# Ten places on TensorE's order get 48 more products that nobody reads

## The chip, the cores and the metric

The kernel runs on one core of a Trainium2 chip. Its time is the device time of one execution in microseconds. Three runs of the kernel before took 400.60, 401.48 and 406.06 us; the median is 401.48 us. The profiled execution is a fourth one, of 399.15 us. Besides TensorE (PE, its weight loads PEld) the core has VectorE (DVE), ScalarE (ACT), GpSimd (POOL) and the queue that issues most DMAs (SP). [...]

## The reference

Four stages follow each other for each token of `x` (128 sequences of 64 tokens, 128 features), and each adds to `x`. Between the stages `_layernorm` normalizes over the features.

```python
x = x + _L0_xattn_ref(_layernorm(x, axis=-1), ctx_1024, ctx_1024, ...)   # A: gated attention, 4 heads
x = x + _L0_ffn_ref(_layernorm(x, axis=-1), ...)                         # B: fp8 rounding, one product, bias
x = x + _L1_xattn_ref(ctx_1024, _layernorm(x, axis=-1), ...)             # C: attention in a window of 4 positions
x = x + _L1_ffn_ref(_layernorm(x, axis=-1), ...)                         # D: r * (relu(k)**2 @ W_v), x mixed with the token before
```

Stage A multiplies scores by a decay made of gates, divides by a normalizer and normalizes each head. Stage B rounds to float8 and multiplies by a weight. Stage C finds a position for each token by a tanh and a sigmoid, takes scores at the positions next to it and sums the context with them. Stage D is a gated feed-forward layer. None of this is changed.

## The kernel before, in words

The 8,192 tokens are cut in 16 groups (g = 0 to 15) of four tiles of 128 tokens (TPG = 4). Each stage of a group is a row of small steps on the five engines. A step is a Python function with the group as its argument: on TensorE `q_transposes(g)`, `gate_products(g)`, `scores_01(g)`, `heads_0(g)`, `ffn(g)`, `window_scores(g)`, `x4_transposes(g)`, `value(g)` and others; on VectorE `h_norm(g)`, `h_apply(g)` (it writes `h_n`, L1157), `d_mix(g)` (L1301), `d_gate(g)` (L1310), `c_add(g)` (it adds into `x_all`, L1274).

The order of the steps on each engine is written out by hand as one long list of calls for each engine. An engine runs its list in order and never passes a step that waits. A step waits on semaphores for its operands, and on TensorE also for its PSUM bank: `read_out[b]` holds what has to have read bank b before it may be written again, and `wait_read_out(b)` waits for that. Banks 0 and 1 hold transposes, gates and scores, banks 2 and 3 the decay (`decay_0`, `decay_1`, which wait for `h_n` of an earlier group) and then the heads, bank 4 stage B, banks 5 and 6 stage C, bank 7 stage D.

TensorE's list also holds steps whose result nobody reads: `spare_products(b, count)` (L1628 to L1632) waits until bank b is read out and issues `count` products of the bfloat16 identity with itself, repeated to 512 columns, each of which starts and ends its own sum. They change nothing in `read_out`, so the next step that uses bank b waits for what it would have waited for anyway. The list before calls for 142 of them, most in groups 0 to 4 and in the last 80 us; between `window_sum(0)` and `window_scores(12)` there is none.

Of the kernel before, what the change touches and what calls it, by code (L numbers as in the profile page):

```python
# [40 lines left out]
def xattn_ffn_two_layers(  # L41
# [24 lines left out]
    with ExitStack() as stack:  # L66
# [1302 lines left out]
        def _(pe):  # L1369
# [277 lines left out]
            gate_products(7); spare_products(7, 2); gates_transpose(6); spare_products(7, 4); gates_transpose(7)  # L1647
# [3 lines left out]
            c_transposes(0); q_transposes(9); ctx_transposes(9); heads_0(3); heads_1(3); gate_products(9)  # L1651
            x_q_transposes(1); window_scores(0); hidden(0); ffn(1); key_weights(9); decay_1(4); decay_0(4)
            scores_01(4); scores_23(4); decay_1(5); decay_0(5); positions(0); ctx_transposes(10); heads_0(4)
            heads_1(4); q_transposes(10); x_q_transposes(2); gates_transpose(9); c_transposes(1); spare_products(7, 4)
            hidden(1); ffn(2); scores_01(5); scores_23(5); positions(1); key_weights(10); window_scores(1)
            gate_products(10); spare_products(7, 2); x_q_transposes(3); q_transposes(11); gates_transpose(10); ffn(3)
            ctx_transposes(11); c_transposes(2); heads_0(5); heads_1(5); hidden(2); key_weights(11); gate_products(11)
            att_transposes(0); spare_products(7, 1); window_sum(0); positions(2); gates_transpose(11); decay_0(6)
            decay_1(6); scores_01(6); scores_23(6); decay_1(7); decay_0(7); ctx_transposes(12); q_transposes(12)
            heads_0(6); heads_1(6); window_scores(2); gate_products(12); c_transposes(3); key_weights(12)  # L1660
            gates_transpose(12); hidden(3); scores_01(7); scores_23(7); att_transposes(1); decay_1(8)
            ctx_transposes(13); x_q_transposes(4); window_sum(1); positions(3); q_transposes(13); x4_transposes(0)
            heads_0(7); heads_1(7); gate_products(13); ffn(4); key(0); window_scores(3); gates_transpose(13)
            x_q_transposes(5); receptance(0); ffn(5); scores_01(8); scores_23(8); decay_0(8); decay_1(9)
            att_transposes(2); decay_0(9); ctx_transposes(14); window_sum(2); c_transposes(4); heads_0(8); heads_1(8)
            value(0); hidden(4); scores_01(9); scores_23(9); positions(4); x_q_transposes(6); window_scores(4)
            key_weights(13); x4_transposes(1); att_transposes(3); ffn(6); key_weights(14); c_transposes(5)
            ctx_transposes(15); heads_0(9); heads_1(9); q_transposes(14); key(1); gate_products(14); window_sum(3)
            hidden(5); q_transposes(15); gates_transpose(14); receptance(1); positions(5); window_scores(5)
            gate_products(15); decay_0(10); att_transposes(4); x4_transposes(2); scores_01(10); scores_23(10)  # L1670
            x_q_transposes(7); c_transposes(6); decay_1(10); decay_0(11); hidden(6); decay_1(11); key(2)
            key_weights(15); gates_transpose(15); heads_0(10); heads_1(10); value(1); window_sum(4); ffn(7)
            positions(6); receptance(2); x_q_transposes(8); scores_01(11); scores_23(11); att_transposes(5); ffn(8)
            decay_0(12); window_scores(6); decay_1(12); x4_transposes(3); window_sum(5); heads_0(11); heads_1(11)
            c_transposes(7); key(3); hidden(7); value(2); x_q_transposes(9); positions(7); scores_01(12)
            scores_23(12); ffn(9); decay_1(13); receptance(3); window_scores(7); decay_0(13); att_transposes(6)
            x4_transposes(4); heads_0(12); heads_1(12); window_sum(6); c_transposes(8); value(3); scores_01(13)
            scores_23(13); key(4); x_q_transposes(10); hidden(8); receptance(4); positions(8); x4_transposes(5)
            ffn(10); heads_0(13); heads_1(13); value(4); att_transposes(7); window_scores(8); key(5); window_sum(7)
            receptance(5); x_q_transposes(11); c_transposes(9); scores_01(14); scores_23(14); hidden(9); value(5)  # L1680
            ffn(11); decay_1(14); decay_0(14); positions(9); x4_transposes(6); att_transposes(8); window_scores(9)
# [44 lines left out]
```

## Time and profile before

| | |
|---|---|
| profiled execution | 399.15 us, its span 397.4 us |
| PE busy, share of the span | 359.1 us, 90% |
| DVE busy | 309.1 us, 78% |
| ACT busy | 287.3 us, 72% |
| POOL busy | 248.0 us, 62% |
| products of `spare_products` (L1632) | 142, 42.5 us busy |
| mean granted TensorE clock | 0.942 of full |
| chain that ended last | PE 27%, issue 25%, POOL 18%, DVE 15%, ACT 11% |

"Busy" of PE counts a product from its start to its modelled end, so that products that follow each other closely overlap. The granted clock is the share of full speed (2.4 GHz) that the chip gives TensorE; at 0.50 it runs at 1.2 GHz. "Idle before" behind a row of the timeline is how long the engine had stood idle, and the arrow names what ended that.

### The profile page before, as it was taken

How to read it: one execution, taken by the hardware profiler on the slowest of the kernel's cores; microseconds unless marked ns; L12 is line 12 of the kernel's file. 1: busy time of each engine (PE TensorE's matmuls, PEld its weight loads, DVE VectorE, ACT ScalarE, POOL GpSimd, SP SyncE). 2: the span in 40 equal slices, each digit the busy share in tenths (PEclk: the TensorE clock that was granted, in tenths of full speed). 3: DMA queues.
4: the chain of work that ended last, by engine and by line, in shares of the span. 5: the costliest groups of instructions: out<-in, count | busy, mean ns of one | idle time of the engine just before them, and what ended most of it. 6: DMA issues, size and time to landing. Idle time of an engine off the chain costs nothing.

```text
span 397.4 us, 13354 instructions
## 1 busy us (share of the span) xinstructions
PE 359.1 (90%) x4596; PEld 252.6 (64%) x4596; DVE 309.1 (78%) x1311; ACT 287.3 (72%) x707; POOL 248.0 (62%) x354
## 2 busy tenths in 40 slices
PE   5698999788999999999799979799988999999984
PEld 2454554375756678767567767686766876676653
DVE  2668858878897999998999997968496897885530
ACT  0778356387787998989795767658587999979441
POOL 3257133768758777946766976667858568844342
PEclk9889999899989999989999969878599999999999
DMA  7900304030100200000011010001001000001010
GB/s 203 257 12 11 110 11 115 16 110 12 56 15 16 59 3 5 4 3 16 4 30 40 8 33 6 30 0 29 28 2 30 28 2 30 26 22 35 27 54 26
DMA packets 31782, 15.15 MB, mean 38 GB/s; under 512 B 4732, under 2 KB 31715, under 8 KB 31715
## 3 DMA queue, kind: packets, MB, share of 16 engines
q1 hardware_dynamic: 30048, 13.85, 12.8%
q8 instruction: 37, 0.61, 0.6%
q10 hardware_dynamic: 1666, 0.45, 0.5%
q14 instruction: 31, 0.25, 0.2%
HBM read 8.85 MB, written 4.19 MB: 33 GB/s over the span
## 4 chain that ended last, share of the span: by engine, by line
PE 27%; issue 25%; POOL 18%; DVE 15%; ACT 11%; ACTq 1%; DMA 1%; POOLq 1%; DVEq 0%
POOL h_s L526 2%; POOL x_all L585 2%; POOL rstd_b L475 2%; PE banks L1632 2%; PE banks L1498 2%; PE banks L1426 2%; PE banks L1603 2%; PE banks L1507 2%; POOL k_act L579 2%; PE banks L1587 2%; PE banks L1622 1%; ACT normed_a L657 1%; ACT normed_d L834 1%; PE banks L1612 1%; POOL v_aug L514 1%
## 5 line engine op out<-in xcount | busy, mean ns | idle before, releaser
L1632 PE MATMUL banks<-ident_bf 128*128 128x512 bf16 x142 | 42.5, 415 | 2.4 <-POOL ident_bf L402 2.4
L526 POOL TENSOR_TENSOR h_s<-h_n,head_scale 128x512 f32<-128x512 f32 x16 | 20.8, 1298 | 23.5 <-DVE h_n L1157 23.4
L766 ACT ACTIVATE normed_c<-x_all,shift_c,rstd_c 128x128 f32<-128x128 f32 x64 | 26.3, 484 | 8.1 <-DVE shift_c L1214 8.0
L585 POOL TENSOR_TENSOR x_all<-x_all,w_raw 128x512 f32<-128x512 f32 x16 | 20.3, 1269 | 17.0 <-DVE w_raw L1310 16.9
L743 ACT ACTIVATE normed_b<-x_all,shift_b,scale_b 128x128 f32<-128x128 f32 x64 | 26.3, 487 | 3.5 <-DVE shift_b L1179 3.3
L1445 PEld LDWEIGHTS banks<-q_t,ctx_t 32*64 32x64 f32 x1024 | 25.4, 132 | 4.9 <-issue 2.4
L1445 PE MATMUL banks<-q_t,ctx_t 32*64 32x64 f32 x1024 | 27.6, 223 | 0.8 <-ACT kw_all L689 0.7
L834 ACT ACTIVATE normed_d<-x_all,shift_d,rstd_d 128x128 f32<-128x128 f32 x64 | 26.3, 485 | 2.5 <-DVE shift_d L1295 2.5
L1612 PE MATMUL banks<-w_mix,x_now 128*128 128x128 f32 x128 | 26.8, 293 | 1.3 <-ACT k_relu L853 1.3
L657 ACT ACTIVATE normed_a<-x_all,shift_a,rstd_a 128x128 f32<-128x128 f32 x64 | 26.2, 485 | 1.3 <-DVE shift_a L984 1.3
L1613 PE MATMUL banks<-w_mix,x_prev 128*128 128x128 f32 x128 | 25.7, 284 | 0.0
L1632 PEld LDWEIGHTS banks<-ident_bf 128*128 128x128 bf16 x142 | 14.4, 107 | 17.3 <-issue 8.8
L1612 PEld LDWEIGHTS banks<-w_mix,x_now 128*128 128x128 f32 x128 | 20.4, 200 | 4.9 <-ACT k_relu L853 4.4
L1310 DVE SCALAR_TENSOR_TENSOR w_raw<-r_tanh,banks 128x512 f32<-128x512 f32 x16 | 10.9, 683 | 16.2 <-PE banks L1622 14.8
L579 POOL TENSOR_TENSOR k_act<-k_relu 128x512 f32<-128x512 f32 x16 | 16.7, 1046 | 8.4 <-ACT k_relu L853 7.5
L555 POOL TENSOR_TENSOR clipped<-clipped,magic 128x512 f32<-128x512 f32 x16 | 20.3, 1269 | 1.1
L533 POOL TENSOR_TENSOR x_all<-x_all,h_s 128x512 f32<-128x512 f32 x16 | 20.3, 1268 | 0.9
L1613 PEld LDWEIGHTS banks<-w_mix,x_prev 128*128 128x128 f32 x128 | 20.4, 201 | 0.0
L1301 DVE SCALAR_TENSOR_TENSOR x_k<-banks,one_less_mu,x_k 128x504 f32<-128x504 f32 x16 | 11.8, 734 | 10.7 <-ACT x_prev L846 10.7
L463 POOL TENSOR_TENSOR rstd_a<-var_eps_a,half_power 128x4 f32<-128x4 f32 x16 | 16.9, 1054 | 5.0 <-ACT normed_a L657 3.9
L1622 PE MATMUL banks<-w_t,k_act 128*128 128x128 f32 x128 | 19.1, 295 | 1.0 <-DVE x_k L1301 0.5
L1426 PE MATMUL banks<-ctx_t,w_t 128*128 128x512 f32 x32 | 18.6, 664 | 1.5 <-ACT ctx_t L665 0.8
(215 smaller groups left out, 1123.6 us busy)
## 6 DMA issues: line engine op xcount, KB each, us to landing
x_all<-in_x_dram SPq DMA_DIRECT2D x16, 256.0 KB, 3.9
ctx_all<-in_ctx_dram SPq DMA_DIRECT2D x16, 256.0 KB, 4.2
out_dram<-x_all SPq DMA_DIRECT2D x16, 256.0 KB, 2.3
gate_rows<-gate_cols SPq DMA_DIRECT2D x128, 2.0 KB
group_parts<-parts SPq DMA_DIRECT2D x48, 20.0 KB, 1.8
w_raw<-in_L_ffn_weight_fp_dram ACTq DMA_DIRECT2D x1, 64.0 KB
w_raw<-in_L_xattn_W_a_dram ACTq DMA_DIRECT2D x1, 64.0 KB
w_raw<-in_L_ffn_W_r_dram ACTq DMA_DIRECT2D x1, 64.0 KB
```

Source lines behind the costliest of these rows:

```text
L526: pool.tensor_tensor(h_s[:, :, :], h_n[:, :, :].rearrange("p (j h) d -> p j (h d)", h=NH), head_scale[:, :].unsqueeze(1).to_broadcast([P, ...
L579: pool.tensor_tensor(k_act[:, :], k_relu[:, :], k_relu[:, :], ALU.mult).then_inc(k_act_ready, 1)
L585: pool.tensor_tensor(x_all[:, g, :, :], x_all[:, g, :, :], y.rearrange("p (j d) -> p j d", j=TPG), ALU.add)\
L657: act.activation(normed_a[g % 2][:, j, :], x_all[:, g, j, :], ACT.Identity, bias=shift_a[g % 2][:, j:j + 1], scale=rstd_a[g % 2][:, j:j + ...
L743: act.activation(normed[B_][:, j, :], x_all[:, g, j, :], ACT.Identity, bias=shift[B_][:, j:j + 1], scale=scale_b[:, j:j + 1]).then_inc(nor ...
L766: act.activation(normed[C_][:, j, :], x_all[:, g, j, :], ACT.Identity, bias=shift[C_][:, j:j + 1], scale=rstd[C_][:, j:j + 1]).then_inc(no ...
L834: act.activation(normed[D_][:, j, :], x_all[:, g, j, :], ACT.Identity, bias=shift[D_][:, j:j + 1], scale=rstd[D_][:, j:j + 1]).then_inc(no ...
L1426: pe.matmul(bank_q[:, :], w_t[:, WA, :], ctx_t[g % RING][:, :], start=True, stop=True).then_inc(kw_in_psum, 1)
L1445: last = pe.matmul(score_ps[h % 2][half, h // 2, j, :], ctx_t[g % RING][head, tokens], q_t[g % RING][head, tokens], start=True, stop=True)
L1612: pe.matmul(bank[7][:, tokens], x_now[:, tokens], w_mix[:, 0, :], start=True, stop=False)
L1613: last = pe.matmul(bank[7][:, tokens], x_prev[:, 2 * j:2 * j + 2, :], w_mix[:, 1, :], start=False, stop=True)
L1632: pe.matmul(bank[b], ident_bf[:, :], ident_bf[:, :].unsqueeze(1).to_broadcast([P, TPG, P]), start=True, stop=True)
```

## The change

The list of TensorE gets 48 more products of `spare_products`, 190 in place of 142: three blocks that were there become longer, and seven are new. No other step is moved, added or taken away on any engine, and no line outside this list differs. The diff rewraps most lines of the list behind the places; its first two lines stand here.

```diff
-            spare_products(7, 5); ctx_transposes(0); spare_products(7, 8); transpose_weights(); spare_products(7, 1)
-            q_transposes(0); spare_products(7, 5); q_transposes(1); spare_products(7, 6); gate_products(0)
+            spare_products(7, 5); ctx_transposes(0); spare_products(7, 16); transpose_weights(); spare_products(7, 1)
+            q_transposes(0); spare_products(7, 5); q_transposes(1); spare_products(7, 13); gate_products(0)
...
```

All ten places, by the step in front of which the products stand:

| place | in front of | bank | before | now |
|---|---|---|---|---|
| 1 | `transpose_weights()` | 7 | 8 | 16 |
| 2 | `gate_products(0)` | 7 | 6 | 13 |
| 3 | `gates_transpose(7)` | 7 | 4 | 9 |
| 4 | `q_transposes(9)` | 7 | 0 | 2 |
| 5 | `window_scores(5)` | 4 | 0 | 6 |
| 6 | `decay_0(12)` | 7 | 0 | 2 |
| 7 | `decay_1(13)` | 6 | 0 | 6 |
| 8 | `heads_0(13)` | 5 | 0 | 7 |
| 9 | `decay_0(15)` | 5 | 0 | 2 |
| 10 | `x_q_transposes(13)` | 4 | 0 | 3 |

TensorE's order around place 7, before. L1528 and L1531 are `ffn(9)`, L1470 to L1474 are `decay_1(13)`, L1612 and L1613 the start of `receptance(3)`:

```order
L1555 MATMUL banks<-vp_col,hid 128x1 x4
L1445 MATMUL banks<-q_t0,ctx_t0 64x64 x32
L1528 MATMUL banks<-bias_parts,ones_bf 128x512
L1531 MATMUL banks<-w_parts,x_q_t 128x128 x12
L1470 MATMUL banks<-causal,ident_bf 128x512
L1472 MATMUL banks<-row_cols,group_parts5 64x512 x2
L1474 MATMUL banks<-group_parts5,pick_row 128x256 x2
L1612 MATMUL banks<-w_mix,x_now 128x128
```

The same place now:

```order
L1555 MATMUL banks<-vp_col,hid 128x1 x4
L1445 MATMUL banks<-q_t0,ctx_t0 64x64 x32
L1528 MATMUL banks<-bias_parts,ones_bf 128x512
L1531 MATMUL banks<-w_parts,x_q_t 128x128 x12
L1632 MATMUL banks<-ident_bf 128x512 x6
L1470 MATMUL banks<-causal,ident_bf 128x512
L1472 MATMUL banks<-row_cols,group_parts5 64x512 x2
L1474 MATMUL banks<-group_parts5,pick_row 128x256 x2
L1612 MATMUL banks<-w_mix,x_now 128x128
```

Six products stand between the last product of `ffn(9)` and the first of `decay_1(13)`; the rest is as it was.

TensorE's order around place 8 now. L1528 and L1531 are `ffn(10)`, L1494 to L1507 are `heads_0(13)` and `heads_1(13)`, L1622 is `value(4)`:

```order
L1596 MATMUL banks<-ident,normed_d 128x128 x4
L1528 MATMUL banks<-bias_parts,ones_bf 128x512
L1531 MATMUL banks<-w_parts,x_q_t 128x128 x12
L1632 MATMUL banks<-ident_bf 128x512 x7
L1494 MATMUL banks<-back,exp_row0 64x16 x2
L1498 MATMUL banks<-v_aug,weights 64x33 x16
L1507 MATMUL banks<-v_aug,weights 64x33 x16
L1622 MATMUL banks<-w_t,k_act 128x128 x4
```

The row of L1632 is the only one that was not there before.

## Rows read from the trace of the kernel before

**Rows 1.** The page: busy time by engine, and the granted clock in 40 slices
```profile
PE 359.1 (90%) x4596; PEld 252.6 (64%) x4596; DVE 309.1 (78%) x1311; ACT 287.3 (72%) x707; POOL 248.0 (62%) x354
PEclk9889999899989999989999969878599999999999
```

**Rows 2.** TensorE's timeline: start us, us, line, tiles, count, idle before
```profile
2.38 2.32 PE L1632 MATMUL banks<-ident_bf 128*128 128x512 bf16 x5 [2.38 <-POOL ident_bf L402]
...
10.51 1.50 PE L1383 MATMUL banks<-ident,w_raw 128*128 128x128 f32 x6 [2.65 <-DMA w_raw<-in_L_ffn_W_v_dram]
...
15.21 1.46 PE L1632 MATMUL banks<-ident_bf 128*128 128x512 bf16 x6
18.96 0.42 PE L1414 MATMUL banks<-q_t,gate_w_q 128*32 128x128 f32 x8 [2.29 <-DVE spare_dve L938]
...
24.25 0.60 PE L1402 MATMUL banks<-ident,normed_a 128*128 128x128 f32 x4
...
70.92 0.33 PE L1433 MATMUL banks<-ident,gate_cols 128*128 128x128 f32 x1 [1.78 <-DVE v_mean L990]
...
90.40 0.66 PE L1402 MATMUL banks<-ident,normed_a 128*128 128x128 f32 x4 [0.83 <-DVE weights L1082]
...
191.66 0.69 PE L1567 MATMUL banks<-kw_all,c_t 128*64 128x64 f32 x16 [1.88 <-DVE x_all L1274]
...
215.87 0.39 PE L1470 MATMUL banks<-causal,ident_bf 128*128 128x512 bf16 x1 [0.84 <-DVE h_n L1157]
...
232.20 0.61 PE L1470 MATMUL banks<-causal,ident_bf 128*128 128x512 bf16 x1 [2.01 <-DVE h_n L1157]
...
255.87 0.40 PE L1494 MATMUL banks<-back,exp_row 32*64 32x16 f32 x4 [2.35 <-DVE h_n L1157]
...
295.76 0.39 PE L1470 MATMUL banks<-causal,ident_bf 128*128 128x512 bf16 x1 [0.83 <-DVE h_n L1157]
...
307.70 0.38 PE L1518 MATMUL banks<-ident_bf,x_q 128*128 128x128 bf16 x4 [1.02 <-DVE x_q L1187]
```

**Rows 3.** Stretches: from:to, length, busy us by engine, clock, DMA share, GB/s
```profile
20.20:23.60 3.40, 3.40 (x10) 1.72 (x11) 3.09 (x20) 2.13 (x6) 2.61 (x5) 0.50 0.05 14
...
231.80:238.60 6.80, 6.40 (x38) 4.94 (x38) 6.23 (x26) 5.05 (x13) 6.30 (x8) 0.50 0.16 45
255.70:262.50 6.80, 6.63 (x90) 6.33 (x92) 4.65 (x17) 2.66 (x6) 6.15 (x7) 0.50 0.01 2
276.20:286.40 10.20, 10.20 (x125) 8.81 (x124) 6.45 (x27) 5.57 (x14) 8.35 (x13) 0.50 0.14 40
296.70:300.10 3.40, 3.40 (x21) 1.88 (x22) 2.26 (x14) 1.93 (x5) 3.07 (x5) 0.51 0.00 0
sum 44.20, PE 42.96 PEld 30.59 DVE 32.44 ACT 27.23 POOL 35.62; mean PE 4.77 PEld 3.40 DVE 3.60 ACT 3.03 POOL 3.96
```

**Rows 4.** The same view, two stretches ahead of a fall of the clock
```profile
112.00:115.40 3.40, 3.40 (x79) 2.99 (x77) 3.27 (x9) 3.40 (x11) 1.55 (x3) 1.00 0.07 14
...
252.30:255.70 3.40, 1.22 (x17) 0.88 (x14) 3.12 (x11) 2.33 (x6) 2.22 (x3) 1.00 0.18 52
```

**Rows 5.** The chain of waits: start us, us, engine, tile, line, count
```profile
91.87 1.05 PE banks L1498 x32
...
256.27 1.85 PE banks L1498 x32
...
259.83 2.00 PE banks L1622 x8
```

**Rows 6.** VectorE's timeline: columns as in Rows 2
```profile
242.41 0.74 DVE L1301 SCALAR_TENSOR_TENSOR x_k<-banks,one_less_mu,x_k 128x504 f32<-128x504 f32 x1 [2.56 <-ACT x_prev L846]
...
261.87 0.69 DVE L1310 SCALAR_TENSOR_TENSOR w_raw<-r_tanh,banks 128x512 f32<-128x512 f32 x1 [2.08 <-PE banks L1622]
...
301.46 0.69 DVE L1310 SCALAR_TENSOR_TENSOR w_raw<-r_tanh,banks 128x512 f32<-128x512 f32 x1 [2.43 <-PE banks L1622]
```

**Rows 7.** ScalarE's timeline: columns as in Rows 2
```profile
21.85 1.65 ACT L657 ACTIVATE normed_a<-x_all,shift_a,rstd_a 128x128 f32<-128x128 f32 x4 [1.27 <-DVE shift_a L984]
```

More of the change, by code:

```diff
@@ L1650, in _ @@
             gate_products(8); key_weights(8); gates_transpose(8); spare_products(7, 2); scores_01(3); scores_23(3)
[L1651 to L1674, printed above, removed]
@@ L1675, in _ @@
-            c_transposes(7); key(3); hidden(7); value(2); x_q_transposes(9); positions(7); scores_01(12)
-            scores_23(12); ffn(9); decay_1(13); receptance(3); window_scores(7); decay_0(13); att_transposes(6)
+            c_transposes(0); spare_products(7, 2); q_transposes(9); ctx_transposes(9); heads_0(3); heads_1(3)
+            gate_products(9); x_q_transposes(1); window_scores(0); hidden(0); ffn(1); key_weights(9); decay_1(4)
+            decay_0(4); scores_01(4); scores_23(4); decay_1(5); decay_0(5); positions(0); ctx_transposes(10)
@@ new lines, in _ @@
+            heads_0(4); heads_1(4); q_transposes(10); x_q_transposes(2); gates_transpose(9); c_transposes(1)
+            spare_products(7, 4); hidden(1); ffn(2); scores_01(5); scores_23(5); positions(1); key_weights(10)
+            window_scores(1); gate_products(10); spare_products(7, 2); x_q_transposes(3); q_transposes(11)
+            gates_transpose(10); ffn(3); ctx_transposes(11); c_transposes(2); heads_0(5); heads_1(5); hidden(2)
+            key_weights(11); gate_products(11); att_transposes(0); spare_products(7, 1); window_sum(0); positions(2)
@@ new lines, in _ @@
+            gates_transpose(11); decay_0(6); decay_1(6); scores_01(6); scores_23(6); decay_1(7); decay_0(7)
+            ctx_transposes(12); q_transposes(12); heads_0(6); heads_1(6); window_scores(2); gate_products(12)
+            c_transposes(3); key_weights(12); gates_transpose(12); hidden(3); scores_01(7); scores_23(7)
+            att_transposes(1); decay_1(8); ctx_transposes(13); x_q_transposes(4); window_sum(1); positions(3)
+            q_transposes(13); x4_transposes(0); heads_0(7); heads_1(7); gate_products(13); ffn(4); key(0)
@@ new lines, in _ @@
+            window_scores(3); gates_transpose(13); x_q_transposes(5); receptance(0); ffn(5); scores_01(8)
+            scores_23(8); decay_0(8); decay_1(9); att_transposes(2); decay_0(9); ctx_transposes(14); window_sum(2)
+            c_transposes(4); heads_0(8); heads_1(8); value(0); hidden(4); scores_01(9); scores_23(9); positions(4)
+            x_q_transposes(6); window_scores(4); key_weights(13); x4_transposes(1); att_transposes(3); ffn(6)
+            key_weights(14); c_transposes(5); ctx_transposes(15); heads_0(9); heads_1(9); q_transposes(14); key(1)
@@ new lines, in _ @@
+            gate_products(14); window_sum(3); hidden(5); q_transposes(15); gates_transpose(14); receptance(1)
+            positions(5); spare_products(4, 6); window_scores(5); gate_products(15); decay_0(10); att_transposes(4)
+            x4_transposes(2); scores_01(10); scores_23(10); x_q_transposes(7); c_transposes(6); decay_1(10)
+            decay_0(11); hidden(6); decay_1(11); key(2); key_weights(15); gates_transpose(15); heads_0(10)
+            heads_1(10); value(1); window_sum(4); ffn(7); positions(6); receptance(2); x_q_transposes(8)
```

43 lines of the change are left out of this document (24 added, 19 removed).

## The prediction, made before the changed kernel was run

> **What bounds the kernel now.** The page comes first. TensorE is busy for 90% of the span and VectorE for 78% [rows 1], and no engine is full. The row of the granted clock has digits under 9 in ten slices, five of them from slice 24 to slice 29 (228 to 288 us), so TensorE does not run at full speed all the time.
>
> The view by stretches says how long and where. Nine stretches, 44.20 us together, have a granted clock of 0.50, so 1.2 in place of 2.4 GHz, and TensorE is busy in 42.96 us of them [rows 3]. The longest is from 276.2 to 286.4 us; two others, of 6.80 us each, begin at 231.8 and 255.7 us. What half the clock costs is seen in the chain: 32 products of `heads_0` take 1.05 us at 91.87 and 1.85 us at 256.27 [rows 5], a ratio of 1.76.
>
> TensorE's timeline then shows what it did before the clock fell. At 18.96 it had waited 2.29 us, and the clock is 0.50 from 20.2. At 232.20 it had waited 2.01 us and at 255.87 it had waited 2.35 us [rows 2]; the clock falls at 231.8 and 255.7 [rows 3]. In the 3.40 us ahead of 255.7 TensorE was busy for 1.22 us [rows 4]. So three of the ten places that get products are right ahead of a fall. A fourth, the wait of 0.83 us at 295.76, is 1 us ahead of the fall at 296.7. But not each fall has a wait: ahead of 115.4, near which another stretch at 0.50 begins, TensorE was busy 3.40 of 3.40 us, with many small products [rows 4].
>
> **What the 48 products cost.** Six of them at full clock take 1.46 us from the start of the first to the modelled end of the last, five at half clock 2.32 us [rows 2]. One product of 512 columns that stands alone takes 0.39 us at full clock (at 215.87) and 0.61 us at half (at 232.20) [rows 2]. So the step from one to the next is (1.46 - 0.39) / 5 = 0.214 us at full clock and (2.32 - 0.61) / 4 = 0.43 us at half, and the 48 take 10.3 us at full clock and 20.6 us at half.
>
> They stand where TensorE waits. The ten waits are 2.65, 2.29, 1.78, 0.83, 1.88, 0.84, 2.01, 2.35, 0.83 and 1.02 us [rows 2], 16.5 us together. In the order of the places the products need 1.71, 1.50, 1.07, 0.43, 1.28, 0.43, 1.28, 1.50, 0.43 and 0.64 us at full clock. Each block fits in its wait, with 0.38 us left at the tightest place (the tenth), so I cost them at nothing. The cover is VectorE's work on `h_n` at four places, its other steps at five and a weight's DMA at the first. If the cover were gone everywhere, the cost would be 10.3 us. At half clock each block would be longer than its wait, 20.6 less 16.5, so 4.1 us in all. The seven new blocks also wait for `read_out` of their bank. On banks 4 and 5 (places 5, 8, 9 and 10) that is an addition of an earlier group, which VectorE's order has ahead of the step that ends the wait now; on banks 6 and 7 it is a reading by ScalarE of a product that TensorE made a step or more earlier. I cost that at nothing too; behind it stands the same wait.
>
> **What a clock that stays up gives back,** stretch by stretch, limited by what the others can use:
> - From 20.2: the 3.40 us hold transposes and nine unread products. Behind them TensorE begins `q_transposes(2)` at 24.25 [rows 2], but its operand is there at 21.85 + 1.65 = 23.50 us [rows 7]. The gain is 0.75 us.
> - From 231.8: TensorE is busy for 6.40 us [rows 3], which at full clock would be 6.40 / 1.76 = 3.6 us, 2.8 us less. VectorE stands idle for 2.56 us before 242.41, waiting for ScalarE's copy of a transpose that this stretch holds up [rows 6]. The gain is 2.6 us.
> - From 255.7: the chain runs through TensorE alone. 6.63 us become 3.8 us, 2.8 us less. VectorE waits 2.08 us before 261.87 for the products at 259.83 [rows 5, 6] and again a little later. The gain lies between 2.1 and 2.8 us; I take 2.7, since TensorE is the only engine on the chain there.
> - From 296.7: 3.40 us become 1.9 us; VectorE waits 2.43 us before 301.46 [rows 6]. The gain is 1.4 us. Two products alone stand against it.
> - At the first place the clock would stay up during the weights' transposes, but what follows waits for VectorE until 18.96 anyway [rows 2]: nothing.
>
> The sum is 0.75 + 2.6 + 2.7 + 1.4 = 7.5 us. The other five stretches, the 10.20 us from 276.2 among them (and the one at the start, that nobody waits for), have no new block right ahead of them. If these went too, TensorE's time in all five would shrink by at most (42.96 - 6.40 - 6.63 - 3.40 - 3.40) x 0.43 = 9.9 us. I count none of this, as they may as well move as go. For the same reason I take three quarters of the 7.5 us: where the clock falls cannot be read from one execution, and a fall like the one near 115.4, without a wait, can come at a new place once everything before it is earlier. That is 5.6 us.
>
> The sum against the profiled execution is 399.15 - 5.6 = 393.5 us. The runs shown have a median of 401.48 us, 2.3 us above it. The changed kernel's median will likely stand above its best execution as well, so I forecast 401.48 - 5.6, rounded to **396.0 us**.
>
> A rule speaks against this change. The Trainium skill, in "TensorE: Matmul & The Clock Gate", section "Why this matters for your kernels", asks that no idle gap between bursts of products be longer than some microseconds, and each of the ten waits is shorter than that. By this rule filling them would gain nothing and the time would stay at 401.5 us. The trace disagrees at three places, where the clock fell right behind waits of 2.29, 2.01 and 2.35 us, though it also shows 1.88 us of waiting before 191.66 with no fall behind it.
>
> **Rivals.**
> 1. *The clock falls elsewhere.* Once the waits are filled, the stretches at 0.50 turn up at other places, as they do now near 115.4 with no wait; the sum of them stays near 44 us. For it: the 10.20 us from 276.2 and the one near 115.4 don't begin at a filled wait. Against it: the two of 6.80 us do. The gain would be 0 to 2 us and the time 399.5 to 401.5 us.
> 2. *All of it goes.* The later stretches were a result of how the work was placed, and with the clock up TensorE runs ahead of VectorE: 7.5 us and the greater part of the other 9.9, say 5.9, so 13.4 us less and 388.1 us. For it: VectorE, ScalarE and POOL have idle time from 276.2 to 286.4 [rows 3]. Against it: no product is added there.
> 3. *The products get on the path* (the other side). The places were picked from waits of one execution. In `decay_1(13)` and `heads_0(13)`, the blocks of six and seven stand in front of the steps from which the next group's weights follow. If `h_n` is ready sooner than now, because TensorE handed VectorE its scores earlier, the wait shrinks while the block keeps its 1.3 to 1.5 us. It decides from the point where a wait is under its block; at half clock that holds for all ten, 4.1 us, and without any cover it is 10.3 us. The likely price is the 4.1 us with no gain beside it, 405.6 us, at worst 401.48 + 10.3 = 411.8 us.
> 4. *No change at all*, since the products are not issued or a wait of `read_out` moves the step behind them. The order shows them issued; the bank guards name additions of earlier groups. I give it no chance of its own.
>
> **How the numbers follow.** My forecast (392 to 398.5 us) has a chance of 0.5, the clock falling elsewhere 0.24, all of it going 0.14, the products on the path 0.12. The range from 389.5 to 404.5 us leaves out the worst third of rival 2 and the upper half of rival 3, and some of each run's scatter (400.60 to 406.06 us now). A measurement of this kernel tells 2% from no change, as its runs differ by 1.4%. Faster by over 2% means under 393.4 us: rival 2 and a fifth of my forecast, 0.14 + 0.10 = 0.24. Slower by over 2% means over 409.5 us, the far end of rival 3: 0.04. Within 2%: 0.72.
>
> **What would show it.** In the profile of the changed kernel the stretches at 0.50 near 20, 232 and 256 us are gone, the mean granted clock rises from 0.942 to 0.96 or more, and VectorE's waits for TensorE before L1301 and L1310 near 242 and 262 us shrink to under 1 us. TensorE's waits at the ten places are shorter by the time of their blocks, and the ten steps start no later than now. Rival 1 would show the mean clock at 0.94 with the ten waits filled; rival 3 would show L1632 in the chain of waits at places 5 to 10 with no idle time behind it. The forecast is wrong if the clock falls as often as now, or if the time won near 232 and 256 us comes back as a longer wait for VectorE or POOL before the end.

## The result and the profile after

The changed kernel takes 388.02 us (median of 4 runs, 384.26 to 388.65) against 402.98 us before (median of 4, 400.60 to 406.06). The ratio is 0.9605 with a 95% interval from 0.9509 to 0.9701: it is faster by 4%, and it lies under my range of 389.5 to 404.5 us. The profiled execution took 388.65 us with a span of 386.9 us.

The comparison behind that ratio leaves out runs that are over 1.5% above the fastest of their kernel, and on this kernel these are the runs in which the clock fell more often (it puts the late blocks alone at 0.986, places 7 and 8 alone at 1.001 and the 26 products of g2_busy at 0.998), so for the experiments I give the mean of all runs.

The page after, the lines that answer to [rows 1]:

```profile
PE 353.9 (91%) x4617; PEld 246.8 (64%) x4644; DVE 308.4 (80%) x1311; ACT 286.4 (74%) x707; POOL 249.3 (64%) x354
PEclk9999999788998999998999999999999999999998
```

VectorE does the same work in 10.5 us less of span. The low digits in slices 24 to 29 are gone. The view by stretches of the changed kernel has four stretches at half clock ahead of the last 5 us:

```profile
73.40:80.20 6.80, 6.04 (x20) 1.88 (x21) 4.73 (x23) 2.73 (x6) 5.70 (x8) 0.50 0.04 8
90.40:93.80 3.40, 3.40 (x19) 2.22 (x17) 3.02 (x12) 2.45 (x6) 2.78 (x3) 0.50 0.05 10
117.70:121.10 3.40, 3.40 (x27) 1.75 (x30) 3.25 (x12) 2.00 (x6) 3.24 (x5) 0.50 0.13 31
175.80:179.20 3.40, 3.40 (x23) 1.98 (x21) 3.12 (x16) 2.60 (x9) 0.74 (x2) 0.51 0.00 0
sum 17.00, PE 16.24 PEld 7.83 DVE 14.12 ACT 9.78 POOL 12.46; mean PE 4.06 PEld 1.96 DVE 3.53 ACT 2.45 POOL 3.11
```

These are 17.0 us in place of 44.20 [rows 3], and none is behind 180 us. The mean clock is 0.974 in place of 0.942.

TensorE's timeline at the places 1, 2, 3, 5, 7 and 8 shows the waits and some of the longer blocks:

```profile
5.55 5.08 PE L1632 MATMUL banks<-ident_bf 128*128 128x512 bf16 x16
10.65 0.86 PE L1383 MATMUL banks<-ident,w_raw 128*128 128x128 f32 x6
...
19.33 0.43 PE L1414 MATMUL banks<-q_t,gate_w_q 128*32 128x128 f32 x8 [1.03 <-DVE spare_dve L938]
...
24.01 0.63 PE L1402 MATMUL banks<-ident,normed_a 128*128 128x128 f32 x4 [0.88 <-ACT normed_a L657]
...
70.71 0.33 PE L1433 MATMUL banks<-ident,gate_cols 128*128 128x128 f32 x1 [0.71 <-DVE v_mean L990]
...
74.16 0.64 PE L1472 MATMUL banks<-row_cols,group_parts 96*64 96x512 bf16 x2 [1.08 <-DVE h_n L1157]
...
192.28 1.46 PE L1632 MATMUL banks<-ident_bf 128*128 128x512 bf16 x6
194.38 0.69 PE L1567 MATMUL banks<-kw_all,c_t 128*64 128x64 f32 x16 [0.64 <-DVE x_all L1274]
...
232.75 1.46 PE L1632 MATMUL banks<-ident_bf 128*128 128x512 bf16 x6
234.92 0.39 PE L1470 MATMUL banks<-causal,ident_bf 128*128 128x512 bf16 x1 [0.71 <-DVE h_n L1157]
...
253.05 1.67 PE L1632 MATMUL banks<-ident_bf 128*128 128x512 bf16 x7
254.79 0.29 PE L1494 MATMUL banks<-back,exp_row 32*64 32x16 f32 x4
```

The waits of 2.29, 1.78, 1.88 and 2.01 us [rows 2] are now 1.03, 0.71, 0.64 and 0.71 us, and the one of 2.35 us is under what the view shows. At full clock the blocks take what was costed: six products 1.46 us, seven 1.67 us. Place 1 is the exception: its 16 products took 5.08 us, the eight of before 2.44 us, so the eight new ones took 2.64 us and not 1.71, and fill the wait of 2.65 us to its end; the step behind them starts at 10.65 in place of 10.51. The row at 24.01 shows why the second place gives back so little: TensorE now waits 0.88 us for `normed_a` and starts 0.24 us earlier than before, not 0.75 us.

The row at 74.16 is a wait with no block right ahead of it, at `decay_1(2)`, a few steps behind place 3. It was 0.55 us before and is 1.08 us now, and the clock falls inside it, at 73.4, for 6.80 us. It does so in both profiles of the changed kernel (here and in g1_again).

VectorE's timeline around the two stretches of 6.80 us and behind them, after:

```profile
242.27 0.74 DVE L1301 SCALAR_TENSOR_TENSOR x_k<-banks,one_less_mu,x_k 128x504 f32<-128x504 f32 x1 [0.32 <-ACT x_prev L846]
...
258.62 0.66 DVE L1310 SCALAR_TENSOR_TENSOR w_raw<-r_tanh,banks 128x512 f32<-128x512 f32 x1
...
291.41 0.69 DVE L1310 SCALAR_TENSOR_TENSOR w_raw<-r_tanh,banks 128x512 f32<-128x512 f32 x1 [0.94 <-PE banks L1622]
```

The waits of 2.56, 2.08 and 2.43 us [rows 6] are 0.32, none that the view shows, and 0.94 us.

The same instruction of VectorE in both traces tells where the time went. Its row before, with the start after behind it in this table:

| VectorE's instruction | before | after | difference |
|---|---|---|---|
| `h_n`, ahead of the stretch from 231.8 | 231.45 | 234.17 | +2.72 |
| `x_k`, behind the stretch from 231.8 | 242.41 | 242.27 | -0.14 |
| `h_n`, ahead of the stretch from 255.7 | 255.08 | 254.00 | -1.08 |
| `w_raw`, behind it | 261.87 | 258.62 | -3.25 |
| `w_raw`, ahead of the stretch from 276.2 | 275.25 | 270.88 | -4.37 |
| `h_n`, behind it | 295.01 | 286.45 | -8.56 |
| `w_raw`, behind the stretch from 296.7 | 301.46 | 291.41 | -10.05 |

The rows of before that are not in [rows 6], word for word:

```profile
231.45 0.69 DVE L1157 TENSOR_TENSOR h_n<-banks,h_rstd 128x512 f32<-128x512 f32 x1
...
255.08 0.69 DVE L1157 TENSOR_TENSOR h_n<-banks,h_rstd 128x512 f32<-128x512 f32 x1
...
275.25 0.69 DVE L1310 SCALAR_TENSOR_TENSOR w_raw<-r_tanh,banks 128x512 f32<-128x512 f32 x1 [1.36 <-POOL x_all L585]
...
295.01 0.69 DVE L1157 TENSOR_TENSOR h_n<-banks,h_rstd 128x512 f32<-128x512 f32 x1
```

and those of after:

```profile
234.17 0.69 DVE L1157 TENSOR_TENSOR h_n<-banks,h_rstd 128x512 f32<-128x512 f32 x1
...
254.00 0.69 DVE L1157 TENSOR_TENSOR h_n<-banks,h_rstd 128x512 f32<-128x512 f32 x1
...
270.88 0.69 DVE L1310 SCALAR_TENSOR_TENSOR w_raw<-r_tanh,banks 128x512 f32<-128x512 f32 x1 [1.36 <-POOL x_all L585]
...
286.45 0.69 DVE L1157 TENSOR_TENSOR h_n<-banks,h_rstd 128x512 f32<-128x512 f32 x1
```

Most of the difference is made across the stretches at half clock that are gone: 2.9 us (231.8), 2.2 to 3.3 us (255.7), 4.2 us (276.2) and 1.5 us or more (296.7); 0.9 us more lies between 242 and 254 us. Ahead of 231 us this execution is 2.7 us later than the one before. Both have 17.0 us at half clock there, but before, the 3.40 us from 9.9 held nobody up and those from 20.2 cost 0.24 us, while after, 6.80 us in place of 3.40 lie near 73 and 3.40 us more at 90.4.

### The profile page after: what moved, and what is told of

Its sections match the earlier page's. It is cut to its first block, busy times and chain, and to the rows that moved or that the text cites. A ratio compares the mean times of both kernels' runs of the same rounds, so it can differ in the third digit from the quotient of the medians.

```text
span 386.9 us, 13423 instructions
## 1 busy us (share of the span) xinstructions
PE 353.9 (91%) x4617; PEld 246.8 (64%) x4644; DVE 308.4 (80%) x1311; ACT 286.4 (74%) x707; POOL 249.3 (64%) x354
## 4 chain that ended last, share of the span: by engine, by line
issue 28%; POOL 26%; PE 22%; DVE 10%; ACT 10%; ACTq 1%; DMA 1%; POOLq 1%; DVEq 0%
POOL rstd_b L475 3%; POOL x_all L585 3%; POOL h_s L526 3%; POOL k_act L579 2%; POOL x_all L533 2%; PE banks L1426 2%; ACT normed_a L657 2%; POOL v_aug L514 2%; PE banks L1445 2%; POOL pg L572 2%; POOL clipped L555 2%; PE banks L1587 1%; POOL magic L548 1%; POOL clipped L540 1%; DMA vp_col<-in_L_xattn_V_p_dram 1%
## 5 line engine op out<-in xcount | busy, mean ns | idle before, releaser
L1632 PE MATMUL banks<-ident_bf 128*128 128x512 bf16 x190 | 53.3, 402 | 2.4 <-POOL ident_bf L402 2.4
L1632 PEld LDWEIGHTS banks<-ident_bf 128*128 128x128 bf16 x190 | 18.6, 104 | 21.0 <-issue 8.2
L585 POOL TENSOR_TENSOR x_all<-x_all,w_raw 128x512 f32<-128x512 f32 x16 | 20.3, 1269 | 17.0 <-DVE w_raw L1310 16.9
L1612 PE MATMUL banks<-w_mix,x_now 128*128 128x128 f32 x128 | 25.8, 284 | 1.3 <-ACT k_relu L853 1.3
L1613 PE MATMUL banks<-w_mix,x_prev 128*128 128x128 f32 x128 | 24.7, 275 | 0.0
L1612 PEld LDWEIGHTS banks<-w_mix,x_now 128*128 128x128 f32 x128 | 19.4, 191 | 4.9 <-ACT k_relu L853 4.4
L555 POOL TENSOR_TENSOR clipped<-clipped,magic 128x512 f32<-128x512 f32 x16 | 20.3, 1271 | 1.1
L533 POOL TENSOR_TENSOR x_all<-x_all,h_s 128x512 f32<-128x512 f32 x16 | 20.3, 1268 | 0.9
L1426 PE MATMUL banks<-ctx_t,w_t 128*128 128x512 f32 x32 | 19.4, 690 | 1.3 <-ACT ctx_t L665 0.8
L1613 PEld LDWEIGHTS banks<-w_mix,x_prev 128*128 128x128 f32 x128 | 19.4, 192 | 0.0
L475 POOL TENSOR_TENSOR rstd_b<-var_eps_b,half_power 128x4 f32<-128x4 f32 x16 | 18.5, 1156 | 1.3
L540 POOL TENSOR_SCALAR clipped<-normed_b 128x512 f32<-128x512 f32 x16 | 9.8, 612 | 14.7 <-ACT normed_b L743 13.7
```

What stands on the lines that cost most here:

```text
L475: pool.tensor_tensor(rstd[B_][:, :], var_eps[B_][:, :], half_power[:, :], ALU.pow).then_inc(rstd_ready[B_], 1)
L533: pool.tensor_tensor(x_all[:, g, :, :], x_all[:, g, :, :], h_s[:, :, :], ALU.add).then_inc(stage_a_done, 1)
L555: pool.tensor_tensor(clipped[:, :], clipped[:, :], magic[:, :], ALU.add).then_inc(shifted_ready, 1)
L585: pool.tensor_tensor(x_all[:, g, :, :], x_all[:, g, :, :], y.rearrange("p (j d) -> p j d", j=TPG), ALU.add)\
L1426: pe.matmul(bank_q[:, :], w_t[:, WA, :], ctx_t[g % RING][:, :], start=True, stop=True).then_inc(kw_in_psum, 1)
L1612: pe.matmul(bank[7][:, tokens], x_now[:, tokens], w_mix[:, 0, :], start=True, stop=False)
```

## The experiments

Each was run in several rounds beside the kernel before, in three series: names with e, with g and with h. The series with h ran on another chip than the other two; the kernel before took 402.0, 403.9 and 403.9 us in them. The second column has the number of runs, the third the mean of all runs with its standard error, the fourth the mean of the kernel before in the same series (29, 17 and 11 runs). The last column is a fit: over all runs of all kernels, time falls by 2.94 us for each 0.01 of mean clock (each kernel with its own constant, 1.2 us left over), and the column has each kernel's time at a clock of 0.93.

| kernel | runs | us | before | ratio | mean clock | us at 0.93 |
|---|---|---|---|---|---|---|
| kernel before, all series | 57 | 402.9 ± 0.5 | | | 0.926 | 401.8 |
| changed kernel, first runs | 4 | 387.2 ± 1.0 | | | 0.978 | 401.2 |
| changed kernel again (g1_again) | 6 | 388.8 ± 1.4 | 403.9 | 0.963 | 0.979 | 403.1 |
| places 1 to 4 (e1_early) | 6 | 402.2 ± 1.9 | 402.0 | 1.001 | 0.933 | 403.2 |
| places 5 to 10 (e2_late) | 12 | 391.9 ± 0.9 | 402.0 | 0.975 | 0.961 | 400.9 |
| places 7, 8 (e3_two) | 12 | 397.1 ± 0.9 | 402.0 | 0.988 | 0.941 | 400.4 |
| places 5, 7, 8 (g3_three) | 6 | 392.4 ± 2.1 | 403.9 | 0.971 | 0.962 | 401.9 |
| thin products (e4_thin) | 12 | 394.2 ± 1.4 | 402.0 | 0.981 | 0.957 | 402.2 |
| 26 where TensorE is busy (g2_busy) | 12 | 408.3 ± 1.1 | 403.9 | 1.011 | 0.927 | 407.6 |
| late and x4 (h1_x4) | 6 | 389.0 ± 1.2 | 403.9 | 0.963 | 0.966 | 399.4 |
| all but places 3, 4 (h3_start) | 6 | 390.4 ± 1.3 | 403.9 | 0.966 | 0.968 | 401.4 |
| twice the products (h2_double) | 6 | 391.7 ± 1.0 | 403.9 | 0.970 | 0.977 | 405.6 |
| 21 more (g4_more) | 6 | 386.6 ± 1.0 | 403.9 | 0.957 | 0.986 | 403.1 |

Most kernels lie within 1.5 us of the kernel before in the last column. g2_busy and h2_double lie above it, which is the cost of their products, and h1_x4 lies 2.4 us under it, more than the scatter makes. So "the clock alone" holds to about 2 us, since a mean clock doesn't say where the falls lie and what waits behind them.

**Theory:** the gain is the clock alone. Each wait is a place where the clock falls in some executions, the block in it takes this fall away, and the products cost nothing while they are covered. **Rival:** the products shift TensorE's steps in time, or help wherever they stand.

### Early blocks, late blocks, and the two ahead of the long stretches

e1_early, its core:

```diff
-            spare_products(7, 5); ctx_transposes(0); spare_products(7, 8); transpose_weights(); spare_products(7, 1)
+            spare_products(7, 5); ctx_transposes(0); spare_products(7, 8); spare_products(7, 8); transpose_weights(); spare_products(7, 1)
```

and places 2 to 4 in the same way.

> The kernel before with the longer and new blocks of places 1 to 4 alone (22 products, before 91 us), none of the later ones. Theory (the gain is the clock, and nearly all of it comes from the stretches behind places 5 to 10): the early blocks give back at most the 0.75 us behind place 2, the later falls of the clock stay, and the ratio to the kernel before is 0.985 to 1.01. Rival (the early blocks shift all that follows so that the later falls go as well): the mean clock rises to 0.97 and the ratio is 0.96 to 0.97.

Measured: ratio 1.001 (0.2 ± 2.0 us slower), mean clock 0.933 against 0.930. As the theory has it for the total. But in its profile the early blocks don't take all early falls away: none is near 20 us, but stretches of 3.4, 6.8 and 10.2 us begin at 12.4, 73.8 and 90.9. Its profiled execution, at 0.918, shows what the late falls cost if nothing is put in their way; four of the later stretches, in the view by stretches of e1_early:

```profile
196.70:210.40 13.70, 13.54 (x129) 7.73 (x126) 9.51 (x36) 7.52 (x16) 11.00 (x14) 0.50 0.08 22
241.10:247.90 6.80, 6.54 (x38) 4.94 (x38) 6.23 (x26) 4.93 (x13) 6.43 (x8) 0.50 0.16 45
264.90:271.70 6.80, 6.60 (x90) 6.31 (x92) 4.65 (x17) 2.67 (x6) 6.12 (x7) 0.50 0.01 2
285.40:295.60 10.20, 10.20 (x125) 8.84 (x125) 6.50 (x27) 5.58 (x14) 8.37 (x12) 0.50 0.15 41
```

The last three are those of [rows 3], 9 us later and with nearly the same busy times. The first was not in the profile before at all.

e2_late, its core:

```diff
-            scores_23(12); ffn(9); decay_1(13); receptance(3); window_scores(7); decay_0(13); att_transposes(6)
+            scores_23(12); ffn(9); spare_products(6, 6); decay_1(13); receptance(3); window_scores(7); decay_0(13); att_transposes(6)
```

and places 5, 6, 8, 9 and 10 in the same way.

> The kernel before with the blocks of places 5 to 10 alone (26 products, from 189 us on). Theory: all falls of the clock between 231 and 300 us go, the mean clock is 0.97 or more, the ratio 0.96 to 0.975. Rival (the early blocks are needed): 0.98 to 1.0.

Measured: 10.1 us less, ratio 0.975, at the edge of what the theory had; the mean clock of 0.961 is under the 0.97 that I named, and one stretch of 10.20 us stayed. A stretch of 6.80 us at 132.9, where the kernel before had none, is new. In the profile of e2_late the one that stayed begins at 272.9:

```profile
272.90:283.10 10.20, 10.20 (x124) 8.47 (x123) 6.31 (x26) 5.67 (x14) 8.37 (x13) 0.50 0.12 35
```

e3_two has the blocks of `decay_1(13)` and `heads_0(13)` only:

```diff
+            scores_23(12); ffn(9); spare_products(6, 6); decay_1(13); receptance(3); window_scores(7); decay_0(13); att_transposes(6)
...
+            ffn(10); spare_products(5, 7); heads_0(13); heads_1(13); value(4); att_transposes(7); window_scores(8); key(5); window_sum(7)
```

> The kernel before with the blocks of places 7 and 8 alone (13 products), ahead of the two stretches of 6.80 us. Theory that the 10.20 us at half clock from 276.2 came from the two stretches ahead of it: it goes too, so 3.3 + 3.3 + 4.2 us less, ratio 0.97 to 0.975. Rival (it stands by itself, and went in the changed kernel by chance of where the clock fell, or by places 9 and 10): only 6.6 us less, ratio 0.98 to 0.99, and the profile still has a stretch at 0.50 that begins between 265 and 280 us.

Measured: 4.9 us less, ratio 0.988, so the rival's number. In its profile no stretch begins between 243 and 297 us, so there the one near 276 was absent, against the rival, while it was present in e2_late, which has the same two blocks. So it doesn't follow from the two stretches ahead of it, and it does not come in every execution. Place 7 is not clean either. The clock fell at 239.0, ahead of its block, while TensorE was busy with `ffn(9)`, and the six products ran at half clock:

```profile
239.00:242.40 3.40, 3.40 (x17) 1.62 (x14) 3.19 (x18) 3.13 (x8) 0.81 (x1) 0.50 0.00 0
```

```profile
239.73 2.77 PE L1632 MATMUL banks<-ident_bf 128*128 128x512 bf16 x6
```

The stretch is 3.40 us in place of the 6.80 us of before. What this profile shows besides is place 5, first in TensorE's timeline, then by stretches:

```profile
195.25 1.12 PE L1567 MATMUL banks<-kw_all,c_t 128*64 128x64 f32 x16 [1.89 <-DVE x_all L1274]
```

```profile
194.60:211.70 17.10, 16.45 (x147) 9.47 (x148) 11.36 (x42) 8.27 (x19) 11.51 (x14) 0.50 0.07 18
```

The wait of 1.88 us, behind which the clock stayed up in the execution that I predicted from [rows 2], has 17.1 us at half clock behind it here.

### Place 5, and the stretch that no block stands ahead of

g3_three is e3_two and:

```diff
-            hidden(5); q_transposes(15); gates_transpose(14); receptance(1); positions(5); window_scores(5)
+            hidden(5); q_transposes(15); gates_transpose(14); receptance(1); positions(5); spare_products(4, 6); window_scores(5)
```

> The kernel before with the blocks of places 5, 7 and 8 alone (19 products). The profile of places 7 and 8 alone had 17.1 us at half clock from 194.6, right behind the wait of place 5, which the profiled execution of the kernel before did not have. Theory (each wait is a place where the clock falls in some of the executions, and each block takes its own away): with place 5 filled no stretch begins between 190 and 200, and the mean is 4 us under that of places 7 and 8 alone: ratio 0.975 to 0.98. Rival (place 5 does nothing): 0.985 to 0.99 as with the two alone.

Measured: ratio 0.971 against 0.988 for the two places alone, 11.5 us under the kernel before against 4.9 us. The difference of 6.6 ± 2.5 us is one standard error above the 4 us that I expected. No stretch begins between 175 and 270 us in its profile.

h1_x4 is e2_late and:

```diff
-            scores_23(13); key(4); x_q_transposes(10); hidden(8); receptance(4); positions(8); x4_transposes(5)
+            scores_23(13); key(4); x_q_transposes(10); hidden(8); receptance(4); positions(8); spare_products(5, 3); x4_transposes(5)
```

> The kernel with the late blocks alone (places 5 to 10), and three products more ahead of x4_transposes(5), where a stretch of 10.2 us at half clock began in the profiles of the kernel before, of the late blocks, of the thin ones and of places 5, 7 and 8 (269 to 276 us). Theory (this stretch is one more fall of its own, that none of the ten blocks is right ahead of): no stretch begins between 265 and 285 in the profile, and where it used to begin in about half of the executions the mean falls by 2 us against the late blocks alone (391.9, ratio about 0.973), to a ratio of 0.965 to 0.97. Rival (it follows from something earlier and comes back elsewhere): ratio as for the late blocks alone, 0.97 to 0.975.

Measured: ratio 0.963, and the stretch is not there; the 20 us around its place in the profile of h1_x4:

```profile
265.00:285.00 20.00, 18.84 (x320) 14.55 (x319) 16.46 (x77) 17.89 (x46) 16.85 (x22) 1.00 0.10 29
```

But the three products don't stand where the expectation puts them. The stretch begins at `x4_transposes(6)`, not at `x4_transposes(5)`: in the kernel before, the step at 275.99 follows `decay_1(14)`, `decay_0(14)` and `positions(9)`. Its row, and the rows of h1_x4 for the block and for that step:

```profile
275.99 0.99 PE L1596 MATMUL banks<-ident,normed_d 128*128 128x128 f32 x4 [0.60 <-DVE w_raw L1310]
```

```profile
252.23 0.81 PE L1632 MATMUL banks<-ident_bf 128*128 128x512 bf16 x3
...
272.46 0.66 PE L1596 MATMUL banks<-ident,normed_d 128*128 128x128 f32 x4 [0.22 <-DVE w_raw L1310]
```

The block is 20 us ahead of the step and just ahead of place 8. So this run doesn't test the theory for this stretch, and since the stretch had not been in each execution, its absence in one profile proves little. The mean is 14.9 us under the kernel before in place of the 10.1 us of the late blocks alone, by 4.8 ± 1.9 us; the mean clock, 0.966 against 0.961, accounts for 1.4 us of that, and the rest is unexplained.

The block that stands where this one was meant to is in g4_more, the last kernel below.

h3_start has all blocks but those of places 3 and 4.

```diff
+            q_transposes(0); spare_products(7, 5); q_transposes(1); spare_products(7, 6); spare_products(7, 7); gate_products(0)
...
             gate_products(7); spare_products(7, 2); gates_transpose(6); spare_products(7, 4); gates_transpose(7)
```

> Places 1, 2 and 5 to 10 (41 products): all but the blocks of gates_transpose(7) and q_transposes(9). The early blocks alone gave nothing (ratio 1.0), the late ones 10 us, all ten 14 to 15. If the 4 to 5 us between come from the two at the start, behind which the clock is at half from 10 and from 20 us in the profiles without them: ratio 0.96 to 0.965 and no stretch at half clock before 70 us. If they come from places 3 and 4, or were chance: ratio 0.97 to 0.975 as with the late ones alone.

Measured: ratio 0.966. Its profile has no stretch at half clock before 72 us, and neither have the two profiles of the changed kernel. The time is between late alone (0.975) and all ten (0.963), and can't be told from either.

### Where the products stand, and what they are

g2_busy puts 26 products where TensorE hardly waits:

```diff
+            decay_1(6); scores_01(6); scores_23(6); decay_1(7); decay_0(7); ctx_transposes(12); spare_products(7, 6); q_transposes(12)
...
+            gates_transpose(12); spare_products(7, 7); hidden(3); scores_01(7); scores_23(7); att_transposes(1); spare_products(7, 6); decay_1(8)
+            ctx_transposes(13); spare_products(7, 7); x_q_transposes(4); window_sum(1); positions(3); q_transposes(13); x4_transposes(0)
```

> The kernel before, and 26 products more (as many as at places 5 to 10) in four blocks between 135 and 155 us, where TensorE waits for nothing over 0.35 us. If it is the filled wait that keeps the clock up, the clock stays at 0.93 and the time grows by what is exposed, 26 x 0.214 = 5.6 us, less some 1 us for a fall that goes: ratio 1.01 to 1.014. If more unread products help wherever they stand, the mean clock rises and the ratio is 0.98 to 1.0.

Measured: ratio 1.011, mean clock 0.927 ± 0.003 against 0.923. At equal clock it is 5.8 us slower than the kernel before, where 26 x 0.214 = 5.6 us was forecast. The rival falls: products that are not in a wait don't raise the clock measurably, and cost their full time. They stand where the profile of the kernel before has no fall, so this does not show what they would do right ahead of one.

e4_thin leaves the ten blocks their length, and uses a sixteenth of the array:

```diff
+            def thin_products(b, count):
+
+                wait_read_out(b)
+                for _ in range(count):
+                    pe.matmul(bank[b][0:32, :], ident_bf[0:32, 0:32], ident_bf[0:32, :].unsqueeze(1).to_broadcast([32, TPG, P]), start=True, stop=True)
```

> All ten places, the same 48 products by count, length (512 columns) and waits, but each on 32 x 32 of the array in place of 128 x 128: the busy time of TensorE is that of the changed kernel, the work in its array a sixteenth. If filling the waits with any instruction keeps the clock up, the ratio is that of the changed kernel, 0.96. If the amount of work in the array counts, the clock falls as before: mean clock near 0.94 and ratio 0.99 to 1.01. If the 48 products helped by their place in time and not by the clock, 0.96 with a mean clock near 0.94.

Measured: neither number. The mean is 394.2 us, 7.8 us under the kernel before and 6 us over the changed kernel (388.2 us over its 10 runs). The twelve runs fall into two groups: seven at 388.0 to 391.8 us with a clock of 0.965 to 0.971, five at 397.5 to 400.5 us with 0.936 to 0.947. The profile is of the first group. Two stretches of it, and the place where the first of the 6.80 us stood:

```profile
20.30:23.70 3.40, 3.38 (x11) 1.76 (x11) 3.03 (x20) 2.13 (x6) 2.61 (x5) 0.50 0.08 22
269.50:279.70 10.20, 10.20 (x125) 8.44 (x123) 6.26 (x26) 5.66 (x14) 8.36 (x13) 0.50 0.13 36
231.80:238.60 6.80, 6.25 (x82) 4.67 (x84) 6.70 (x27) 6.52 (x16) 6.15 (x8) 1.00 0.17 47
```

In this execution the clock stayed up at 231.8 behind thin products, and fell at 20.3, behind place 2, where neither profile of the changed kernel has a fall (nor has g3_three, which has no block there). The means lie between the kernel before and the changed kernel, which speaks for both, that the wait is filled and what the array does in it; how much of each was not measured.

### The size of the cover, and more of the same

h2_double has each added block twice as long:

```diff
+            scores_23(12); ffn(9); spare_products(6, 12); decay_1(13); receptance(3); window_scores(7); decay_0(13); att_transposes(6)
```

> All ten blocks with twice the added products (96 in place of 48). By the waits of the profile before, what sticks out over them is 0.77, 0.71, 0.36, 0.03, 0.68, 0.02, 0.55, 0.65, 0.03 and 0.26 us, 4.1 us together (3.3 us without the first place, behind which nobody waits). Theory (time = clock part + exposed part, at 2.9 us for each 0.01 of clock): the mean clock is that of the changed kernel or a little more, 0.98, and at equal clock the kernel is 3 to 4.5 us slower; mean 390 to 392 us, ratio 0.967 to 0.973. Rival (the cover is wider than the profile's waits, since a TensorE at full clock comes earlier and waits longer): no slower than the changed kernel, 0.96 to 0.965.

Measured: 391.7 us at a mean clock of 0.977; at equal clock 3.8 ± 0.7 us over the kernel before. As the theory has it, from the waits of [rows 2]. In TensorE's timeline of h2_double the block of `heads_0(13)` now ends at 252.72, and the step behind it starts without a wait at 252.64:

```profile
249.53 3.19 PE L1632 MATMUL banks<-ident_bf 128*128 128x512 bf16 x14
252.64 0.29 PE L1494 MATMUL banks<-back,exp_row 32*64 32x16 f32 x4
```

g1_again is the changed kernel in the second series:

```diff
-            scores_23(12); ffn(9); decay_1(13); receptance(3); window_scores(7); decay_0(13); att_transposes(6)
+            scores_23(12); ffn(9); spare_products(6, 6); decay_1(13); receptance(3); window_scores(7); decay_0(13); att_transposes(6)
```

(and the other nine).

> The changed kernel itself (its longer blocks written as two calls, the same order on every engine), beside the next three and with as many runs. If early and late blocks only add up, its mean is that of the late ones alone, 10 us under the kernel before, and the 14.7 us of the first four runs were partly chance. If they help each other: 13 to 15 us under it, ratio 0.963 to 0.968. By either, the mean clock of a run explains its time at 2.5 to 3 us for each 0.01.

Measured: 15.1 us less, ratio 0.963. Late alone gave 10.1 us and early alone -0.2 ± 2.0 us, so all ten give 5.2 ± 2.8 us more than the parts together. That is not clear of noise.

g4_more adds 21 products to the changed kernel, among them:

```diff
+            spare_products(7, 1); scores_01(2); scores_23(2); spare_products(7, 3); decay_1(2); decay_0(2); spare_products(7, 3); decay_0(3)
...
+            hidden(1); ffn(2); scores_01(5); scores_23(5); spare_products(7, 2); positions(1); key_weights(10); window_scores(1)
```

> The changed kernel and 21 more unread products: in waits that its profile still shows (ahead of decay_1(2), scores_01(3), decay_1(4), decay_0(10) and two x4_transposes) and, exposed, two each ahead of positions(1) and positions(4), behind which its clock falls in each profile so far. Theory: the mean clock rises from 0.977 to 0.985 or more and the time falls by 2 to 4 us, ratio 0.955 to 0.96. Rival (what is left of falls is not worth the exposed 0.9 us and the waits that vanish): the same as the changed kernel, 0.963 to 0.97.

Measured: the clock rises to 0.986 and the mean is 386.6 ± 1.0 us against 388.2 ± 0.9 us over ten runs of the changed kernel. It is the fastest version here, by 1.6 ± 1.3 us, which these runs can't tell from none. Three of its products fill the wait ahead of `decay_1(2)`, and the stretch near 73 is not in its profile. Three more stand ahead of `x4_transposes(6)`, where the stretch of 10.20 us begins in other profiles, and it is absent:

```profile
266.98 0.81 PE L1632 MATMUL banks<-ident_bf 128*128 128x512 bf16 x3
267.62 0.60 PE L1596 MATMUL banks<-ident,normed_d 128*128 128x128 f32 x4
```

But a stretch of 6.80 us begins at 280.8 in its place. The stretches near 116 and 175 us, ahead of which this kernel has two products each outside of a wait, are absent too, as they are in the profile of g1_again without such products.

**All 13 profiles together** (the kernel before, the changed kernel and the eleven above) say at which places blocks and falls go together:

| place | without its block | with its block |
|---|---|---|
| 1 | in 6 of 6 | in 1 of 7 (e1_early) |
| 2 | in 4 of 6 | in 1 of 7 (e4_thin) |
| 5 | in 3 of 4 | in 0 of 9 |
| 7 | in 3 of 3 | in 1 of 10 (e3_two) |
| 8 | in 3 of 3 | in 0 of 10 |
| 9 | in 5 of 5 | in 1 of 8 (g4_more) |
| `x4_transposes(6)` | in 8 of 12 | in 0 of 1 |

Counted are the profiles in which a stretch at half clock begins between 3.4 us ahead of the place's step and 2.1 us behind it. Each profile is one execution, and most blocks come and go together (places 7 and 8 are alone in e3_two, and g3_three adds place 5 to them), but taken together the rows are the best evidence that a block takes away the fall at its own place. Near 73 us, behind place 3, a block changes little: a stretch begins between 71.5 and 75 us in 7 of 7 profiles without it and in 4 of 6 with it.

## Why the prediction was wrong

- **What bounds the kernel, and the cost of the products: right.** The products are covered: at a clock of 0.93 the changed kernel takes 401.2 and 403.1 us in its two series, the kernel before 401.8 us. Uncovered ones cost 0.22 us each (g2_busy), against 0.214, and six at half clock took 2.77 us (e3_two), where the steps of the prediction give 0.61 + 5 x 0.43 = 2.76. Only at place 1 did the added products take longer, 2.64 us in place of 1.71; its step started 0.14 us later.
- **The terms of the three later stretches: right.** I had 2.6, 2.7 and 1.4 us; the traces show 2.9, 2.2 to 3.3, and 1.5 or more. The 0.75 us of the start came out as 0.24 us: I had taken the operand's end from the trace before, 23.50, and it is 23.87 now.
- **"I count none of this": wrong.** This is the step that failed. The stretch of 10.20 us from 276.2 had no new block right ahead of it, so I let it stand at nothing. It was absent in both profiles of the changed kernel, and gave 4.2 us between the first two traces, most of what the 10.5 us between them have over my 5.6 us. It begins behind a wait of 0.60 us, at 275.99, that I had not weighed. It is a fall that comes in some executions: of the nine profiles of other kernels that have no products at `x4_transposes(6)` (the kernel before left out), seven have it and e3_two and h1_x4 don't, and four of the seven (e2_late, e4_thin, h2_double, h3_start) are of kernels with the late blocks in. So its absence in the changed kernel's two profiles may be partly luck, and counting it as always there was wrong. Why it was absent there stays open: no kernel tests its place alone, and in g4_more, which has products right ahead of it, a shorter one of 6.80 us comes from 280.8 instead.
- **"I take three quarters of the 7.5 us": right in kind.** It takes off 1.9 us for falls at new places. Two falls, near 73 and 90 us, were longer or new, and left this execution 2.7 us later at 231 us.
- **The base: wrong, and that is the other part.** I set the forecast 2.3 us above the sum, since the runs of the kernel before stand that far above their profile. The median of the changed kernel lies 0.6 us under its profile instead. So the 8.0 us between 396.0 and 388.02 are 4.9 us between the profiles, 2.3 and 0.6 us from this, and the rounding. Behind it: I read one execution with a clock of 0.942 as the typical one. Over 57 runs of the kernel before the mean is 0.926, and 8 are at 0.942 or more. A usual execution has more falls than the profile showed, among them the one at place 5, to which I gave no gain at all since the clock had stayed up there. From 0.942 to 0.926 is 4.7 us at 2.94 us for 0.01; the mean of the 57 runs lies 3.8 us above the profiled one. With this, 10.5 us between the two profiled executions become 14.7 us between the means.
- **Rivals.** Number 2, all of it going, gave 388.1 us and had a chance of 0.14; 388.02 us was measured. That the number fits is luck in part: 17.0 us at half clock stayed, the stretch of 10.20 us is still in four kernels with the late blocks, and part of the gain comes from falls that the first profile did not have. Number 1 (falls elsewhere) came only at 73 and 90 us, and number 3 (on the path) did not come; the price of the third, 4.1 us for blocks longer than their waits, was measured in h2_double as 3.8 us.
- **The signs.** The stretches near 20, 232 and 256 us are gone, the mean clock is 0.974, and VectorE's two waits are 0.32 us and under what the view shows, all as forecast. That the ten steps start no later did not hold: the one of place 5 starts at 194.38 in place of 191.66, the one of place 7 at 234.92 in place of 232.20, behind the longer stretches near 73 and 90 us.
- **The rule of the Trainium skill** that I weighed ("TensorE: Matmul & The Clock Gate", section "Why this matters for your kernels"), by which gaps this short would cost nothing, does not hold here: without the ten blocks the mean is 402.9 us, with them 388.2 us.

What stays open: whether the early blocks add to the late ones what they don't give alone, what makes the clock fall where TensorE doesn't wait, why a fall at `x4_transposes(6)` comes in some executions, and how the filled time and the work of the array share in keeping the clock up.

## What to carry to other kernels

One profile of a kernel whose clock falls and rises shows one draw of it. Look at the mean clock of all runs first: here it explains the times of each kernel to 1.2 us, and tells most of the worth of a change before any wait is read. Then take each wait of TensorE as a place where the clock may fall, also where it did not in this profile. Fill it with unread products up to the length of the wait, since those cost nothing here, while each one beyond it costs its full 0.2 us; products on the whole array did more than thin ones (388.2 against 394.2 us). Then look at the profile again for waits that have grown, as the one ahead of `decay_1(2)` did. And check in the trace that a product stands ahead of the step that was meant: the same function with another group number is another place.

## What the runs showed of the hardware

The same kernel took 391.98 to 408.06 us over 57 runs, 46 on one chip and 11 on another, with mean clocks from 0.959 to 0.913; the correlation is -0.94. On the first chip alone it spans the same 391.98 to 408.06 us. A stretch of 3.4 us at half clock costs 1.3 us by the fit (it lowers the mean clock by 0.0043), and 1.4 to 1.5 us by the steps between the first two traces at 231.8, 276.2 and 296.7. The clock fell also where TensorE was busy, with many small products on parts of the array: near 116 us, ahead of which it was busy for 3.40 of 3.40 us [rows 4], in 10 of the 13 profiles, and near 175 us in 7.
